# A recommender's forward pass on one core: tiles of 128, 128, 64, 64 and four of 32 rows, and the second bias added by ScalarE

### What does this kernel compute?

```python
pooled = emb_table[x].sum(axis=2)          # x: (512, 26, 8)
feat = pooled.reshape(512, 1664)
for w1, b1, w2, b2 in layers:              # hidden widths 1024, 1024, 512
    h = relu(feat @ w1 + b1)
    feat = relu(h @ w2 + b2 + feat)
return sigmoid(feat @ lin_w + lin_b)
```

### Which lines change?

The batch is cut into tiles of 128, 128, 64, 64, 32, 32, 32 and 32 rows. How many chunks of the next tile are summed between two products now depends on the sizes of the two tiles. In all tiles but the last ScalarE adds the second bias to the features, one operation for each chunk of 128 features, where VectorE did it in one operation. The last tile gathers into 64 columns, of which it needs 52, where it had 32. In tiles of 32 rows the first layer's first product now completes its banks in turn over the last slab alone, not over the last four.

```diff
-TILES = [128, 128, 128, 64, 32, 32]
+TILES = [128, 128, 64, 64, 32, 32, 32, 32]
-REDUCED_AFTER = [[1] * 6, [1] * 6, [2] * 6, [2] * 6, [1] * 6, [0] * 6]
+REDUCED = {(128, 128): [1, 1, 1, 1, 1, 1], (128, 64): [2, 2, 2, 2, 1, 1], (64, 64): [1, 1, 1, 1, 1, 0],
+           (64, 32): [2, 3, 2, 2, 2, 0], (32, 32): [1, 2, 1, 1, 1, 0]}
+REDUCED_AFTER = [REDUCED[pair] for pair in zip(TILES, TILES[1:])] + [[0] * 6]
-RING, LAST_RING = 80, 32
+RING, LAST_RING = 80, 64
     def h_bankwise(self, n):
-        return {1: 3, 2: 1, 4: 4}[self.side]
+        return {1: 3, 2: 1, 4: 4 if n else 1}[self.side]
...
 # VectorE
-                    dve.wait_ge(bank_done, banks_before(t, n, True))
-                    nc.vector.tensor_tensor(feat[:, :, 0:m], feat[:, :, 0:m],
-                                            params[:, B2[n]:B2[n] + FC].unsqueeze(2).to_broadcast([P, FC, m]),
-                                            ALU.add).then_inc(residual_ready, 1)
+                    if tile.last:
+                        dve.wait_ge(bank_done, banks_before(t, n, True))
+                        nc.vector.tensor_tensor(feat[:, :, 0:m], feat[:, :, 0:m],
+                                                params[:, B2[n]:B2[n] + FC].unsqueeze(2).to_broadcast([P, FC, m]),
+                                                ALU.add).then_inc(residual_ready, 1)
...
 # ScalarE, between the first and the second product of layer n
+                    if not tile.last:
+                        act.wait_ge(bank_done, banks_before(t, n, True))
+                        for k in range(FC):
+                            last = nc.scalar.activation(feat[:, k, 0:m], feat[:, k, 0:m], ACT.Identity,
+                                                        bias=params[:, B2[n] + k:B2[n] + k + 1])
+                        last.then_inc(residual_ready, 1)
```

More of the change, by code:

```diff
@@ L25 @@
 QUAD = QCHUNKS * P + REST
-TILES = [128, 128, 128, 64, 32, 32]
+TILES = [128, 128, 64, 64, 32, 32, 32, 32]
 LAST = len(TILES) - 1
 FIRST_ROW = [sum(TILES[:t]) for t in range(len(TILES))]
-REDUCED_AFTER = [[1] * 6, [1] * 6, [2] * 6, [2] * 6, [1] * 6, [0] * 6]
+REDUCED = {(128, 128): [1, 1, 1, 1, 1, 1], (128, 64): [2, 2, 2, 2, 1, 1], (64, 64): [1, 1, 1, 1, 1, 0],
+           (64, 32): [2, 3, 2, 2, 2, 0], (32, 32): [1, 2, 1, 1, 1, 0]}
+REDUCED_AFTER = [REDUCED[pair] for pair in zip(TILES, TILES[1:])] + [[0] * 6]
 EARLY = [0] + [sum(r) for r in REDUCED_AFTER[:-1]]
-BAG_UNITS = [[4, 4, 4, 1]] * 5 + [[4, 4, 4, 1]]
-RING, LAST_RING = 80, 32
+BAG_UNITS = [4, 4, 4, 1]
+RING, LAST_RING = 80, 64
 AREA = 16
@@ L96, in bag_order @@
     def bag_order(self):
-        units = BAG_UNITS[self.t]
-        return list(enumerate(u for u, count in enumerate(units) for _ in range(count)))
+        return list(enumerate(u for u, count in enumerate(BAG_UNITS) for _ in range(count)))
     def slabs(self):
@@ L132, in bag_units_before @@
 def bag_units_before(t):
-    return sum(len(BAG_UNITS[i]) for i in range(t))
+    return t * len(BAG_UNITS)
 class Chunk:
@@ L399, in copy_bags @@
             def copy_bags(tile, u):
-                begin, count = sum(BAG_UNITS[tile.t][:u]), BAG_UNITS[tile.t][u]
+                begin, count = sum(BAG_UNITS[:u]), BAG_UNITS[u]
                 unit = bag_units_before(tile.t) + u
@@ L430, in _ @@
                 t, m = tile.t, tile.m
-                for u in range(len(BAG_UNITS[t])):
+                for u in range(len(BAG_UNITS)):
                     copy_bags(tile, u)
@@ L559, in bags_first @@
                             turn_bags(tile, u)
-                        if not tile.last and u + 1 < len(BAG_UNITS[t]):
+                        if not tile.last and u + 1 < len(BAG_UNITS):
                             turn_bags(tile, u + 1)
```

### What did one profiled run look like?

One profiled execution on the slowest core, in us unless ns is written; L12 is line 12 of the kernel. 1 busy time (PEld: TensorE's weight loads), 2 busy tenths in 40 slices (PEclk: granted clock), 3 DMA queues, 4 the chain that ended last, 5 costly groups with the idle time before them and its releaser, 6 DMA issues.

```text
span 1127.1 us, 9310 instructions
## 1 busy us (share of the span) xinstructions
PE 573.0 (51%) x3741; PEld 318.6 (28%) x3741; DVE 164.2 (15%) x202; ACT 99.0 (9%) x226; POOL 795.5 (71%) x836
## 2 busy tenths in 40 slices
PE   0000002026999503005999803003899969876887
PEld 0000001012546301002546501001445644444455
DVE  0101010011221201001212210100212311110111
ACT  0000000000101200000111200000011211110111
POOL 6777777777777777777777777777777777776400
PEclk9999996558999856557999956556899989997889
DMA  9921113115254313114362513113453656578694
GB/s 363 393 56 27 26 27 100 27 43 170 69 176 123 107 27 100 27 26 115 105 205 65 172 26 85 43 27 101 118 162 77 203 176 211 172 265 302 221 359 150
DMA packets 63561, 147.78 MB, mean 131 GB/s; under 512 B 17435, under 2 KB 17566, under 8 KB 63518
## 3 DMA queue, kind: packets, MB, share of 16 engines
q1 hardware_dynamic: 34276, 102.83, 25.6%
q0 software_dynamic: 26624, 27.32, 12.1%
q10 hardware_dynamic: 2618, 17.04, 3.9%
HBM read 147.12 MB, written 0.00 MB: 131 GB/s over the span
## 4 chain that ended last, share of the span: by engine, by line
POOL 60%; issue 21%; PE 10%; DMA 7%; DVE 1%; ACT 1%; SPq 0%; ACTq 0%
POOL rows L331 60%; PE acc L511 8%; DMA slot<-w 5%; PE turned L478 1%; DMA rows<-table,idx_all 1%; DMA w_sb<-w 1%; DVE summed L358 1%; DVE bags L347 0%; PE turned L467 0%; ACT by_batch L411 0%; ACT hidden L417 0%; ACT feat L417 0%; PE lin_ps L600 0%; DMA idx_all<-idx 0%; DVE feat L375 0%
## 5 line engine op out<-in xcount | busy, mean ns | idle before, releaser
L331 POOL DMA_INDIRECT rows<-table,idx_all x832 | 795.3, 956 | 272.2 <-issue 251.7
L511 PE MATMUL acc<-slot,feat 128*32 128x128 f32 (+4 forms) x1604 | 268.6, 405 | 25.4 <-DMA slot<-w 22.5
L464 PE MATMUL turned<-consts,bags 128*128 128x128 f32 x39 | 10.5, 406 | 496.1 <-DVE bags L347 496.1
L511 PE MATMUL acc<-w_sb,hidden 128*128 128x416 f32 (+3 forms) x1280 | 241.7, 442 | 13.6 <-ACT hidden L417 12.8
L511 PEld LDWEIGHTS acc<-slot,feat 128*32 128x32 f32 (+2 forms) x1604 | 139.1, 153 | 132.6 <-issue 87.4
L347 DVE TENSOR_REDUCE bags<-rows 128x128 f32<-128x1024 f32 (+2 forms) x78 | 96.1, 1251 | 532.0 <-DMA rows<-table,idx_all 532.0
L511 PEld LDWEIGHTS acc<-w_sb,hidden 128*32 128x32 f32 (+2 forms) x1280 | 119.0, 147 | 108.3 <-issue 80.3
L464 PEld LDWEIGHTS turned<-consts,bags 128*128 128x128 f32 x39 | 6.4, 199 | 502.4 <-DVE bags L347 415.3
L358 DVE TENSOR_TENSOR summed<-turned,feat 128x384 f32<-128x384 f32 (+4 forms) x72 | 32.2, 447 | 214.7 <-PE turned L478 104.2
L411 ACT ACTIVATE by_batch<-acc 128x416 f32<-128x416 f32 (+4 forms) x88 | 39.9, 453 | 250.5 <-PE acc L511 250.5
L404 ACT ACTIVATE feat<-turned 128x512 f32<-128x512 f32 (+4 forms) x24 | 9.6, 402 | 568.6 <-PE turned L464 529.4
(11 more groups left out here) (12 smaller groups left out, 22.7 us busy)
## 6 DMA issues: line engine op xcount, KB each, us to landing
slot<-w SPq DMA_DIRECT2D x149, 512.0 KB, 5.3
slot<-w SPq DMA_DIRECT2D x65, 256.0 KB, 3.1
w_sb<-w ACTq DMA_DIRECT2D x2, 6656.0 KB, 37.9
rows<-table,idx_all POOLq DMA_INDIRECT x832, 2.5
w_sb<-w ACTq DMA_DIRECT2D x1, 3328.0 KB, 58.2
w_sb<-w SPq DMA_DIRECT2D x13, 256.0 KB, 7.8
rows<-w SPq DMA_DIRECT2D x5, 512.0 KB, 9.3
w_sb<-w SPq DMA_DIRECT2D x2, 512.0 KB, 7.0
```

Of the source, the lines that this page charges most:

```text
L331: nc.gpsimd.indirect_dma_start(rows[:, (chunk.begin + g) * DIM:(chunk.begin + g + 1) * DIM], None, table_d, bass.IndirectOffsetOnAxis(ap=i ...
L464: last = nc.tensor.transpose(out, bag, ident)
L511: last = nc.tensor.matmul(acc[s][j * m:(j + 1) * m, 0:blocks[s].width], source[:, order[at][0], 0:m], weights_at(at)[:, column:column + bl ...
```

### How long did it take before?

| what | before |
|---|---|
| time, median of 3 runs | 1132.31 us (1130.17 to 1132.62) |
| time of the profiled execution | 1129.1 us |
| its span | 1127.1 us |
| TensorE matmul busy | 573.0 us (51%) |
| VectorE busy | 164.2 us (15%) |
| ScalarE busy | 99.0 us (9%) |
| GpSimd busy | 795.5 us (71%), 832 gathers of 0.956 us |
| idle between gathers ("issue") | 251.7 us |
| granted TensorE clock, mean | 0.827 |
| DMA | 147.78 MB, 131 GB/s on average |

### Faster or slower?

Slower: a run takes 0.93% more time than it did.

| what | before | after |
|---|---|---|
| time, median (6 runs each) | 1131.09 us | 1141.76 us (1137.35 to 1145.78) |
| ratio to before | | 1.0093, 95% interval 1.0069 to 1.0118 |
| profiled execution, span | 1129.1, 1127.1 us | 1145.78, 1143.8 us |
| DMA | 147.78 MB | 182.14 MB |
| mean duration of a gather | 956 ns | 944 ns |

The change made the kernel 0.9% slower. The profiled execution is the slowest of the six.

A forecast was written before the change was run, and what follows sets the result against it. Gathers were taken to bound the kernel until 788 us, TensorE from there. The tiles gave 340 us against 339, so +1, and 1 us in all was added for small costs: 1134 us, between 1125 and 1144.

The forecast's parts named there:

- What bounds the kernel: Whole kernel: gathers, one starting every 1.26 us, bind until 788 us; from there TensorE has one tile after another.
- The swap of a 128-row tile for two of 32: From 788 us to the end: 74 + 3 x 70 + 56 = 340 us against 339, so +1.
- A short tile at 70 us: Middle tiles of 32 rows: computation takes 70 us each, above the 66 us of their 52 gathers, so gathers bind none.
- The clock: Short tiles on TensorE: 67 us each would end the kernel at about 1125 us; a further sagging clock costs 3 each.
- The bias: ScalarE: 13 small operations a layer, 3.0 us, nearly hidden in 3.2 us of idling; VectorE's 0.6 us was hidden too.
- Ring and bank order: Last tile's own columns gain nothing at the end; the first layer's other bank order gives something back within 1 us added.

### Why was the prediction right in direction and wrong in its terms?

The forecast was 1134 us, slower by 2, between 1125 and 1144; the time was 1141.8, slower by 10.7. The direction and the range held. The main cause is the new tiles: with the tiles changed alone the kernel took 1145.5 us beside 1130.7, so +14.8 us. Moving the bias to ScalarE gave about 5 us of it back: the changed kernel with the bias on VectorE took 1147.0 us. That the range held is in part luck: the tiles alone lie outside it, and what brought the time back in is a gain that the forecast did not have.

- **What bounds the kernel, taken as the gathers until 788 us and TensorE from there: half right.** That holds for the kernel after, whose fourth tile gets its last rows near 786 us. In the kernel before the gathers bind longer: its fourth tile, of 64 rows, waits 7.9 us for its last chunk, until 926 us. The gathers bound none of the tiles of 32 rows, as forecast.
- **The swap of a 128-row tile for two of 32, taken as +1: wrong, +15.** The stretch from 788 to 927 us was booked as 139 us of the 128-row tile. That tile ended at 908; the other 19 us were already those of the 64-row tile, 8 of them waiting for rows. So the part of the 128-row tile that was given up was worth 117 us, and the 64-row tile, booked at 74, takes 79 when its rows are there. With the tiles alone changed, and both kernels cut from 791 us, the pieces are 80 (791 to 871), 72, 73, 72 and 53, in all 350 us; before they were 117, 94, 69 and 54, in all 335. Two short tiles for the one of 128 rows cost 28 us, and the 64-row tile gives 14 back, 8 of them its wait; the other pieces add 1. That is the mis-sized term.
- **A short tile at 70 us: too low.** It was 72 to 73 us with the tiles alone, and 73 to 77 in the profiled execution of the whole change. The reason is w1: a tile of 32 rows streams as many bytes as one of 128. With half of each slab left out in the three middle tiles they took 56 to 65 us and the kernel 1103.8 us. With the tiles alone TensorE waited 16.8 us on average for slabs in each, beside 13.9 in the one such tile of before, at nearly the same clock (0.77 to 0.79 beside 0.80); these 3 us are the difference to its 69. Why the slabs came later there no run shows.
- **The clock, named as the risk on both sides: right as a mechanism.** TensorE waited 43.8 us for slabs in the three middle tiles, and its granted clock, which has the levels 1.2 and 2.4 GHz, was 0.71 to 0.77 of full speed on average. With one more matmul, which nothing reads, ahead of each slab it was 0.93 to 0.98, the tiles took 68 to 70 us instead of 73 to 77, and the kernel took 1130.8 us, level with before. The feature products, which wait for no slab, took 10.7 us of TensorE in the second of these tiles instead of 15.0. So the low clock holds about 11 us of the changed kernel's time, the added matmuls' own cost not counted. Not all of it is the change's: in the kernel before with the bias on ScalarE the same matmuls, in its one such tile, took 4.6 us off (1122.9 to 1118.3; the tile fell from 70.8 to 66.2), which leaves some 6 us for the change, an estimate from two differences. The Trainium skill, page "TensorE: Matmul & The Clock Gate", section "HAM oscillation — how this bites in real kernels", describes thin products that drop to the lower level while they wait for loads. The traces here agree, with 0.71 to 0.77 beside 0.93 to 0.98.
- **The bias, taken as nearly hidden and worth nothing: half right.** On ScalarE it is hidden in the tiles of 32 rows (2.85 us of work, then up to 2.2 us idle). What was missed is what it did on VectorE. There each addition of 128x1664 took 1.88 us, and a gather that started meanwhile took, for example, 1.76 us instead of 0.94. In the kernel before 12 gathers lost 10 us so, 8.8 of them before the last rows that TensorE waits for. With nothing changed but the bias on ScalarE all gathers but the first took 0.94 to 0.95 us, those last rows came 8.4 us sooner, and the kernel fell from 1131.2 to 1122.9 us. VectorE's own time was free, but the gathers bound the kernel up to 926 us. In the new tiles they bind only up to 788 us, so less comes through: with the bias back on VectorE in the changed kernel gathers lost 6.3 us by then and the time rose by 5.2 us.
- **Port contention.** The Trainium skill, page "SBUF — State Buffer", section "Who interferes with whom", states that a VectorE instruction with two SBUF inputs contends with a GpSimd instruction that reads SBUF. The bias addition has two, the gather reads its row numbers from SBUF, and the trace agrees (1.76 us beside 0.94). The same section infers that an addition of two tensors leaves the generation of DMA descriptors alone. Here such an addition held up an indirect gather; whether at the reading of the row numbers or at the descriptors no run separates.
- **Ring and bank order, taken as nothing at the end: right.** Putting back either left the ratio at 1.009 to 1.010.

Left open: no run tells whether the kernel with old tiles and all other parts of the change (0.996, 0.9943 to 0.9977) is truly behind that with the bias alone (0.9929, 0.9905 to 0.9953). Their intervals overlap; in the one profile of each the last rows come at the same time (918 us), and the tiles behind them take longer in the first.

### What carries over to other kernels?

Cut a stretch by what the engine does at its borders, not by where the chain of waits has a gap: the 19 us booked to the wrong tile, 8 of them a wait for rows, hid the cost of the swap. When each tile streams all weights, splitting one tile in two adds a full pass over them, and short tiles pay twice, in waiting and in a lower clock; cheap matmuls ahead of the loads that TensorE waits for held the clock at 0.93 to 0.98 and took 15 us off three tiles. An operation that is off the critical path in its own engine's time can still sit on it through another engine: look at the durations of the bounding engine's instructions while it runs, as the 12 gathers of 1.25 to 2.4 us among 832 of 0.94 show.

### What did the runs show of the hardware that was not expected?

- One matmul of 128x224 more ahead of each of 27 slabs made the middle tiles shorter, although in the second tile these matmuls were 18.4 us of busy time by the lines by form: 222.6 us became 207.4 for three tiles. In the last tile, where TensorE waits only 1.9 us for slabs, they cost 10 us (54 to 64.6).
- An addition of two SBUF operands on VectorE held a gather on GpSimd beyond its own end: one gather began at 593.06, the addition ended at 594.00, the gather at 594.82. In all 12 cases of the kernel before the gather ended 0.81 or 0.82 us after the addition, whether it had begun 1.6 or 0.4 us ahead of that end.
